# A conditioned two-block kernel on eight cores: norm rows made by TensorE, no weight rounding on POOL, a product taken pair by pair, one POOL step per quantisation

## The chip, the cores and the metric

The kernel runs on the 8 cores of one Trainium2 chip, one launch, no traffic between the cores: each core takes 2 of the 16 batches. The time is the device time of the slowest core in microseconds (us). The engines of a core are TensorE (PE in the rows, PEld for its weight loads), VectorE (DVE), ScalarE (ACT), GpSimd (POOL) and SyncE (SP), which issues all loads and stores of this kernel.

## The reference

Two blocks follow each other on x of 16 x 256 x 256. `silu`, `sigmoid`, `softmax` and `gelu` are the usual ones.

```python
def L0(x, t, c, ...):                        # block L0
    cond = concat([t, c]) @ Wc + bc
    a1, g1, be1, a2, g2, be2 = split(cond, 6)
    h = layernorm(x, ln1_g, ln1_b) * (1 + g1) + be1
    Q, K, V = h @ Wq + bq, h @ Wk + bk, h @ Wv + bv
    x = x + a1 * (softmax(Q K' / sqrt(256)) @ V)
    h = layernorm(x, ln2_g, ln2_b) * (1 + g2) + be2
    h = gelu(gelu(h @ W1 + b1) @ W2 + b2)
    return x + a2 * h

def bitlinear(x, w, nw, b=0):                # block L1's product
    xn = x * rsqrt(mean(x**2) + 1e-8) * nw
    s = 127 / clip(max|xn|, 1e-5)
    xq = round(xn * s) / s                   # a row of integers and a scale
    ws = 1 / clip(mean|w|, 1e-5)
    wq = clip(round(w * ws), -1, 1) / ws     # ternary weights
    return xq @ wq.T + b

def L1(x, c, ...):
    h = bitlinear(silu(c), wa0); gate, up = split(bitlinear(h, wa1), 2)
    h = bitlinear(silu(gate) * up, wa2); h = bitlinear(h, wa3, ba3)
    params = bitlinear(rmsnorm(h, wr), wa4, ba4)       # 6 rows of 256 per batch
    s1, sc1, gm1, s2, sc2, gm2 = split(params, 6)
    mx = layernorm(x) * (1 + sc1) + s1
    i, f = bitlinear(mx, wi, ni), sigmoid(bitlinear(mx, wf, nf))
    o = scan(silu(i) * (1 - f), f)                     # h[t] = f[t] h[t-1] + i[t]
    o = rmsnorm(o, gn) * silu(bitlinear(mx, wg, ng))
    x = x + gm1 * bitlinear(o, wo, no)
    m = layernorm(x) * (1 + sc2) + s2
    gate, up = split(bitlinear(m, wm1, nm1), 2)
    return x + gm2 * bitlinear(silu(gate) * up, wm2, nm2)
```

## The kernel before

Names with `:0` and `:1` up to the end of block L0 are the two batches of a core, 256 tokens each, as two tiles of 128 partitions. In block L1 a unit is 128 tokens by 256 features, so there are four (`:0` to `:3`; units 0 and 1 are batch 0). What each engine does is one table of names, `ORDER`; every engine walks the whole table and carries out the entries that it owns, in that order, each of which waits on semaphores for its inputs. So an entry that waits holds all later entries of its engine.

Block L0 is fp32: `xn1T`, `hT`, `k_mm`, `q_mm`, `v0_mm`, `v1_mm`, `s_mm`, `exp`, `probT_mm`, `av_mm`, `x2` are the attention, `xn2T`, `h2T`, `up0` to `up3` with `g0` to `g3`, `down0`, `down1`, `gelu2`, `gate2`, `back`, `x3` the MLP. The conditioning of L0 is `cond_mm0`, `cond_mm1` (a product with the two halves of Wc) and what follows.

Beside it runs L1's conditioning: `ada0` to `ada5`, five ternary layers and a norm on two vectors per core. Each weight needs the sum of its absolute values (`abs_...`, on ScalarE or VectorE), the mean over the partitions (`sum`, `mean`), a rounding with it (`round_...`, fp32 to int16, line 1227 on VectorE, 690 on ScalarE, 583 on POOL) and the limits of -1 and 1 (`tern_...`, `t0` to `t11`, VectorE). wa4 has 1,536 x 1,536 weights: twelve chunks of 128 rows (`abs_a0` to `a11`), whose mean is `mean4`, and twelve pieces of a pair of chunks by one half of the columns (`round_r0` to `r11`, `t0` to `t11`). `ada5_mm0` multiplies the first half of wa4's columns after t0 to t5, `ada5_mm1` the second after t6 to t11 (72 matmuls each, line 1714). `ada5_y` scales the result, `spread` copies it to all partitions by TensorE, `rows` copies that to SBUF: six rows per batch, scales and shifts of L1.

In L1 a unit goes: `ln3_moments`, `mx_a`, `mx_b` (VectorE), `z_i`, `z_f`, `z_g` (POOL, times the norm rows), `am` (VectorE, largest magnitude), `sq_a` (ScalarE, sum of squares, line 783), `a_rstd` (POOL, lines 591 to 599: add epsilon, power -1/2, product with the weights' means, product with the root), `scales_ifg` (VectorE, lines 943 to 952: dx, dq, qs), `round`, transposes `qT`, `int`, products `yi`, `yf`, `yg`, then `si`, `th`, `sg`, `forget`, `scan`, `ob`, `vv`, quantisation o and `yo`, `gate_o`, `x4`; then the same pattern with `my`, quantisation m, `gates`, `val`, `silu`, `u0`, `u1`, quantisation u, `y_mm`, `gate_u`, `x5`, `store`. So a core makes 16 quantisations: a, o, m and u of four units.

The norm rows (ni, nf, ng, gn, no, nm1, nm2: 2,560 values) and two bias rows are loaded as full tiles, the same on all 128 partitions: `load_rows` (1,280 KB) and `load_bcv` (256 KB). The loads stand in one queue in the order of the table; those of wa4's pairs 4 and 5 (`load_p4`, `load_p5`) wait for `cond_mm1`, since they take Wc's place, those of wm1 and wm2 for `x2` of batch 1.

## Time and profile before

| | us |
|---|---|
| runs shown (3) | 188.75, 189.05, 189.33; median 189.05 |
| the profiled execution, run | 187.86 |
| its span, slowest core (core 2) | 186.1 |
| spans of the cores, least and most | 180.9, 186.1 |
| granted TensorE clock of the cores | 0.794 to 0.825 |

| engine | busy us | share of the span |
|---|---|---|
| TensorE | 135.6 | 73% |
| VectorE | 123.9 | 67% |
| ScalarE | 109.8 | 59% |
| POOL | 94.1 | 51% |

The shares are means over stages with different limits. 27.09 MB are moved, nearly all before 93 us. "Releaser" in a row is what ended the engine's idle time before it.

### The profile page before, as it was taken

To read this page: it belongs to the slowest core of one execution; us is meant where nothing else is said; L and a number is where in the kernel's file an instruction comes from. 1 tells how busy PE (TensorE), PEld (TensorE's weight loads), DVE (VectorE), ACT (ScalarE), POOL (GpSimd) and SP (SyncE) were. 2 spreads that over 40 slices of the span, in tenths; PEclk is the share of its full clock that TensorE was granted. 3 is DMA by queue.
4 is the path that set the end of the run, shared out by engine and by line. 5 is a ranking of instruction groups with operands and counts; after the bars stand their busy time and mean duration, and the time that the engine had idled before them with its cause. 6 is when DMAs were issued, how large, how long until landed. Compare 5 with 4: busy or idle time off the path is not lost. (4 is left out here: it accounts for less than half of the span.)

```text
span 186.1 us, 2669 instructions; the slowest of 8 cores (180.9 to 186.1 us)
## 1 busy us (share of the span) xinstructions
PE 135.6 (73%) x777; PEld 89.5 (48%) x779; DVE 123.9 (67%) x355; ACT 109.8 (59%) x207; POOL 94.1 (51%) x177
## 2 busy tenths in 40 slices
...
GB/s 50 263 347 284 336 329 353 322 306 314 348 356 328 303 347 144 0 306 298 350 9 0 4 0 0 4 0 0 4 0 0 0 4 30 28 0 2 0 0 56
DMA packets 5390, 27.09 MB, mean 146 GB/s; under 512 B 640, under 2 KB 1152, under 8 KB 3712
## 3 DMA queue, kind: packets, MB, share of 16 engines
...
## 5 line engine op out<-in xcount | busy, mean ns | idle before, releaser
L683 ACT ACTIVATE tern_wm<-arena 128x1536 bf16<-128x1536 f32 (+5 forms) x17 | 25.0, 1470 | 3.7 <-DMA arena<-wm_dram 2.2
L1501 PE MATMUL bank<-arena,w 128*128 128x256 f32 x64 | 18.0, 441 | 1.9 <-ACT arena L720 1.3
L1394 PE MATMUL bank<-identh,arena 128*128 128x128 f16 x72 | 10.2, 273 | 9.9 <-ACT arena L833 9.6
L1646 PE MATMUL bank<-arena,feat 128*2 128x512 f32 (+1 forms) x32 | 13.5, 581 | 4.2 <-DMA arena<-Wc_dram 4.2
L1501 PEld LDWEIGHTS bank<-arena,w 128*128 128x128 f32 x64 | 13.8, 223 | 5.4 <-issue 1.7
L1594 PE MATMUL bank<-tern_wm,arena 128*128 128x512 bf16 x30 | 13.1, 558 | 3.7 <-ACT arena L792 2.3
L1512 PE MATMUL bank<-arena,w 128*128 128x256 f32 x64 | 14.3, 382 | 1.3 <-ACT arena L767 1.3
L1394 PEld LDWEIGHTS bank<-identh,arena 128*128 128x128 f16 x72 | 6.1, 118 | 15.8 <-ACT arena L833 13.3
L1512 PEld LDWEIGHTS bank<-arena,w 128*128 128x128 f32 x64 | 12.0, 190 | 3.0 <-ACT arena L767 0.9
L534 POOL TENSOR_SCALAR ada_ve_b<-ada_ss_b 128x2 f32<-128x2 f32 x6 | 1.1, 191 | 24.0 <-DVE ada_ss_b L1286 24.0
L697 ACT ACTIVATE cond_rows<-bank 2x512 f32<-2x512 f32 (+1 forms) x4 | 1.7, 472 | 18.2 <-PE bank L1646 18.2
L561 POOL TENSOR_TENSOR ln_ve<-ln_mv,eps_ln 128x2 f32<-128x2 f32 x4 | 1.0, 249 | 21.7 <-DVE ln_mv L901 21.7
L609 POOL TENSOR_TENSOR arena<-arena 128x512 f32<-128x512 f32 x2 | 3.2, 1622 | 16.4 <-DVE arena L1185 16.2
L1192 DVE TENSOR_REDUCE absum<-arena 128x1 f32<-128x1536 f32 (+1 forms) x5 | 10.8, 2166 | 0.0
L690 ACT ACTIVATE arena<-arena,winv 128x1536 int16<-128x1536 f32 (+1 forms) x6 | 10.5, 1784 | 0.3 <-DVE winv L1211 0.3
L1433 PE MATMUL bank<-arena 128*128 128x256 f32 x32 | 9.7, 454 | 0.7 <-ACT arena L756 0.7
L1646 PEld LDWEIGHTS bank<-arena,feat 128*2 128x2 f32 x32 | 2.8, 92 | 14.1 <-issue 12.6
L783 ACT ACTIVATE arena<-arena 128x256 bf16<-128x256 f32 (+1 forms) x12 | 7.5, 625 | 3.3 <-DVE arena L923 1.7
L618 POOL TENSOR_TENSOR arena<-arena,rows 128x256 f32<-128x256 f32 x12 | 9.0, 766 | 0.5 <-DVE arena L923 0.5
L1405 PE MATMUL bank<-tern_wm,arena 128*128 128x256 bf16 x32 | 5.8, 343 | 4.3 <-DVE arena L1041 2.4
L1227 DVE TENSOR_SCALAR arena<-arena,winv 128x1536 int16<-128x1536 f32 (+3 forms) x8 | 8.7, 1096 | 0.1
L1400 PE MATMUL bank<-ident,arena 128*128 128x128 f32 x24 | 6.2, 361 | 3.3 <-DVE arena L1062 1.7
...
## 6 DMA issues: line engine op xcount, KB each, us to landing
...
rows<-rows_dram SPq DMA_DIRECT2D x1, 1280.0 KB, 16.6
...
```

Source lines behind the costliest of these rows:

```text
L618: gp.tensor_tensor(z3[j][b.p], mx[b.p], nrow[("ni", "nf", "ng")[j]], ALU.mult).then_inc(s["z3_ready"], 1)
L683: sc.activation(weight_junk[:, 2 * H * C - size:2 * H * C], x, ACT.Abs, accum_out=absum[:, j:j + 1]).then_inc(s["absum_act"], 1)
L690: sc.activation(out, place, ACT.Copy, scale=winv[:, j:j + 1]).then_inc(s["rounded_act"], 1)
L783: sc.activation(junk[k][b.p], src(b), ACT.Square, scale=scale, accum_out=ss[:, column_of(b)]).then_inc(s[ready], 1)
L1192: ve.tensor_reduce(absum[:, j:j + 1], summand(n), AX.X, ALU.add, apply_absolute_value=True).then_inc(s["absum_dve"], 1)
L1227: ve.tensor_scalar(out, place, winv[:, j:j + 1], None, ALU.mult).then_inc(s["rounded_dve"], 1)
L1394: last = te.transpose(unit_bank(b, which).bitcast(f16)[:, a * P:(a + 1) * P], zh[:, (first + a) * P:(first + a + 1) * P, 0], identh[:, :])
L1433: last = te.matmul(bank[bk_][:, j * D:(j + 1) * D], xT[:, k, j * P:(j + 1) * P], w[:, k, :], start=k == 0, stop=k == K - 1)
L1501: last = te.matmul(bank[3 - q % 2][:, m * S:(m + 1) * S], w1[:, k, (2 * q + m) * P:(2 * q + m + 1) * P], h2T[:, k, :], start=k == 0, stop= ...
L1512: last = te.matmul(bank[3][:, c * S:(c + 1) * S], w2[:, k, c * P:(c + 1) * P], g[:, k, :], start=k == 0, stop=k == HC - 1)
L1594: last = te.matmul(unit_bank(b, which), qTm[b.p][:, k * P:(k + 1) * P], tern["wm1"][:, k, col:col + 512], start=k == 0, stop=k == C - 1)
L1646: last = te.matmul(bank[bk_][0:NB, 0:hi - lo], tcT[:, k * NB:(k + 1) * NB], wc[:, k, 3 * D * h + lo:3 * D * h + hi], start=k == 0, stop=k ...
```

## The change

- *Norm rows.* The rows and the bias rows are loaded once, as 6 partitions of 512 values (`row_source`), right after the features. Six fp32 matmuls of one row each with a one-hot column of the identity, widened to 128 columns, copy them to all partitions in PSUM (`norm_mm0`, `norm_mm1`), ScalarE copies them to SBUF (`norm_rows0`, `norm_rows1`), and gn is negated and scaled there. The two loads of 1,280 and 256 KB and VectorE's `negated_gn` go.
- *Rounding.* The six roundings of POOL (wi, wf, wg, wo, r6, r11) are VectorE's.
- *wa4's product.* `m0` to `m11`: each takes one pair of chunks for one half of the columns, 12 matmuls, as soon as that pair's ternary is made, into columns of its own; `ada5_y` sums the six pairs by one reduction.
- *Quantisation.* The sum of squares takes one more column, a constant that stands for epsilon, so POOL's part is one power. VectorE makes the reciprocal of it as the floor, then dx and, now ahead of dq, qs.
- *PSUM operands.* `mx_a` and `my_a` write PSUM, `mx_b` and `my_b` read it; `si` stays in PSUM for `forget`. `yg` goes to the other bank and waits for fT in place of si; the wait for sg moves from `ipT_mm` to `ob`.
- *Loads.* x of batch 0 first; wa2, wa3 and x of batch 1 ahead of Wc's second half; pairs p0, p1, p4, p5; chunks 6 and 7 of wa4 as two loads (`a7`, `a6`); wm2 and wm1 with a semaphore each.
- *Order.* The whole table is new.

```diff
+            def norm_mm(h):
+                def part(_):
+                    pe.wait_ge(s["rows_loaded"], 16)
+                    for k, bk_ in ROW_PLACES[h]:
+                        last = te.matmul(bank[bk_][:, :], ident[0:ROW_CHUNKS, k:k + 1].broadcast_to([ROW_CHUNKS, P]), row_source[:, :],
+                                         start=True, stop=True)
+                    last.then_inc(s["row_mm"], 1)
...
-                 "act": in_order("round_", ["wa3", "r0", "r2", "r4", "r8", "r10", "wm2"]),
-                 "pool": in_order("round_", ["wi", "wf", "wg", "wo", "r6", "r11"])}
+                 "act": in_order("round_", ["wa3", "r0", "r2", "r4", "r8", "r10", "wm2"])}
...
-                gp.tensor_tensor(q["ve"][:, col], q["ss"][:, col], eps[:, 0:1], ALU.add).then_inc(ready, 1)
-                wait(pool, ready, b, 1, 3)
-                gp.tensor_tensor(q["r"][:, col], q["ve"][:, col], neg_half[:, 0:1], ALU.pow).then_inc(ready, 1)
-                wait(pool, ready, b, 2, 3)
-                if k == "a":
-                    if b.i == 0:
-                        pool.wait_ge(s["wmean_ifg_ready"], 1)
-                    gp.tensor_tensor(q["rw"][:, :, b.p], q["r"][:, col].broadcast_to([P, 3]), wmean_ifg[:, :], ALU.mult)
-                gp.tensor_tensor(q["fl"][:, col], q["ve"][:, col], q["r"][:, col], ALU.mult).then_inc(ready, 1)
+                gp.tensor_tensor(q["r"][:, col], q["ss"][:, col], neg_half[:, 0:1], ALU.pow).then_inc(ready, 1)
...
+                root, floor = q["r"][:, p:p + 1], q["floor"][:, p:p + 1]
+                wait(dve, s[f"q{k}_r"], b)
+                floors[0] += 1
+                made = floors[0]
+                ve.reciprocal(floor, root).then_inc(s["floors"], 1)
                 wait(dve, s[f"q{k}_am"], b, J, J)
...
-                ve.scalar_tensor_tensor(out=q["dx"][:, :, p], in0=q["am"][:, :, p], scalar=1.0 / 127.0,
-                                        in1=q["fl"][:, p:p + 1].broadcast_to([P, J]),
-                                        op0=ALU.mult, op1=ALU.max).then_inc(steps_, 1)
+                dve.wait_ge(s["floors"], made)
+                dx, qs, dq = (q[n][:, p, :] for n in ("dx", "qs", "dq"))
+                ve.tensor_scalar(dx, q["am"][:, p, :], floor, 1.0 / 127.0, ALU.max, ALU.mult).then_inc(steps_, 1)
                 wait(dve, steps_, b, 1, 3)
+                ve.reciprocal(qs, dx).then_inc(steps_, 1)
                 if J == 1:
-                    ve.scalar_tensor_tensor(out=q["dq"][:, :, p], in0=q["dx"][:, :, p], scalar=step, in1=q["r"][:, p:p + 1],
+                    ve.tensor_scalar(dq, dx, root, step, ALU.mult, ALU.mult).then_inc(steps_, 1)
+                else:
+                    if b.i == 0:
+                        dve.wait_ge(s["wmean_ifg_ready"], 1)
+                    ve.scalar_tensor_tensor(out=dq, in0=dx, scalar=root, in1=wmean_ifg[:, :],
                                             op0=ALU.mult, op1=ALU.mult).then_inc(steps_, 1)
...
-                ve.scalar_tensor_tensor(out=out[b.p], in0=src, scalar=LN[k][1][:, b.p, 0:1], in1=rows[:, 1, :],
+                ve.scalar_tensor_tensor(out=shifted(b, k), in0=src, scalar=LN[k][1][:, b.p, 0:1], in1=rows[:, 1, :],
...
-                    pe.wait_ge(s["wtern4"], PAIRS * (h + 1))
+                    h, pair = divmod(n, PAIRS)
                     pe.wait_ge(s["ada_q"], 5)
+                    pe.wait_ge(s["wtern4"], T_ORDER.index(f"t{n}") + 1)
```

POOL, from the end of block L0's second norm to the first unit's quantisation, before (`L583` rounds weights, `L547` and `L549` are the root of the third norm, `L618` multiplies by a norm row, `L591` to `L599` are the quantisation's root):

```order
L583 TENSOR_SCALAR tern_wg<-arena1,winv 128x512
L583 TENSOR_SCALAR arena1<-arena1,winv 128x1536
L547 TENSOR_TENSOR ln3_ve<-ln3_mv,eps_ln34 128x1
L549 TENSOR_TENSOR ln3_rstd<-ln3_ve,neg_half 128x1
L547 TENSOR_TENSOR ln3_ve<-ln3_mv,eps_ln34 128x1
L549 TENSOR_TENSOR ln3_rstd<-ln3_ve,neg_half 128x1
L618 TENSOR_TENSOR arena1<-arena1,rows 128x256 x3
L591 TENSOR_TENSOR qa_ve<-qa_ss,eps_D 128x1
L593 TENSOR_TENSOR qa_r<-qa_ve,neg_half 128x1
L598 TENSOR_TENSOR qa_rw<-qa_r,wmean_ifg 128x3
L599 TENSOR_TENSOR qa_fl<-qa_ve,qa_r 128x1
```

The same place of POOL now, from the end of the second norm (`L590`) on:

```order
L590 TENSOR_SCALAR arena0<-arena0,ln2_rstd,ln2_shift 128x256 x2
L563 TENSOR_TENSOR ln3_ve<-ln3_mv,eps_ln34 128x1
L565 TENSOR_TENSOR ln3_rstd<-ln3_ve,neg_half 128x1
L626 TENSOR_TENSOR arena1<-arena1,rows 128x256
L607 TENSOR_TENSOR qa_r<-qa_ss,neg_half 128x1
L563 TENSOR_TENSOR ln3_ve<-ln3_mv,eps_ln34 128x1
L565 TENSOR_TENSOR ln3_rstd<-ln3_ve,neg_half 128x1
L626 TENSOR_TENSOR arena1<-arena1,rows 128x256 x4
```

No weight is rounded ahead of the third norm's root, and a quantisation has one row in place of four.

TensorE, from the down product of batch 0 (`L1512`) to batch 1's up product (`L1501`), before (`L1714` is wa4's product, `L1413` a transpose of block L0, `L1632` a sum over the partitions, `L1733` the spreading of wa4's result):

```order
L1512 MATMUL bank3<-arena0,w12 128x256 x16
L1714 MATMUL bank7<-ada_aq,arena1 128x2 x72
L1413 MATMUL bank2<-ident,arena0 128x128 x4
L1632 MATMUL bank0<-absum,ones 128x4
L1413 MATMUL bank2<-ident,arena0 128x128 x4
L1501 MATMUL bank3<-arena0,w12 128x256 x4
L1501 MATMUL bank2<-arena0,w12 128x256 x4
L1733 MATMUL bank4<-ident,ada_rows0 128x128 x4
L1733 MATMUL bank5<-ident,ada_rows0 128x128 x2
```

The same place now (`L1556`, `L1774`, `L1678`, `L1455`, `L1795` and `L1545` in the same roles):

```order
L1556 MATMUL bank3<-arena0,w12 128x256 x16
L1774 MATMUL bank7<-ada_aq,arena1 128x2 x72
L1678 MATMUL bank0<-absum,ones 128x4
L1455 MATMUL bank2<-ident,arena0 128x128 x4
L1795 MATMUL bank4<-ident,ada_rows0 128x128 x4
L1795 MATMUL bank5<-ident,ada_rows0 128x128 x2
L1455 MATMUL bank2<-ident,arena0 128x128 x4
L1795 MATMUL bank6<-ident,ada_rows0 128x128 x4
L1795 MATMUL bank7<-ident,ada_rows0 128x128 x2
L1545 MATMUL bank3<-arena0,w12 128x256 x4
```

Both spreadings of the first half's rows moved ahead of batch 1's up product; the 72 matmuls of wa4 are now six groups with a wait each.

VectorE at the end of the program, the quantisation of the last unit's u, before (`L932` is the largest magnitude, `L943` to `L952` the scales, `L1041` and `L1079` the integers and the gated result):

```order
L932 TENSOR_REDUCE qu_am<-arena1 128x1
L943 SCALAR_TENSOR_TENSOR qu_dx<-qu_am,qu_fl 128x1
L948 SCALAR_TENSOR_TENSOR qu_dq<-qu_dx,wstep,qu_r 128x1
L952 RECIPROCAL qu_qs<-qu_dx 128x1
L1041 TENSOR_SCALAR arena1<-bank3 128x512
L1079 SCALAR_TENSOR_TENSOR arena1<-bank0,qu_dq,arena1 128x256
L1079 SCALAR_TENSOR_TENSOR arena1<-bank2,qu_dq,arena1 128x256
```

The same place now:

```order
L963 TENSOR_REDUCE qu_am<-arena1 128x1
L975 RECIPROCAL qu_floor<-qu_r 128x1
L982 TENSOR_SCALAR qu_dx<-qu_am,qu_floor 128x1
L984 RECIPROCAL qu_qs<-qu_dx 128x1
L986 TENSOR_SCALAR qu_dq<-qu_dx,qu_r,wstep 128x1
L1121 SCALAR_TENSOR_TENSOR arena1<-bank0,qu_dq,arena1 128x256
L1081 TENSOR_SCALAR arena1<-bank3 128x512
L1121 SCALAR_TENSOR_TENSOR arena1<-bank2,qu_dq,arena1 128x256
```

One row is added per quantisation, and qs changed places with dq.

## Rows read from the trace of the kernel before

**Rows 1.** Busy time by stage, core 2: us from:to, length; engines; clock, DMA share, GB/s

```profile
76.30:87.50 11.20, 9.75 (x110) 8.43 (x110) 9.67 (x20) 9.37 (x14) 5.46 (x7) 1.00 0.73 219
87.50:113.30 25.80, 22.22 (x105) 18.68 (x106) 20.33 (x52) 18.54 (x32) 23.73 (x24) 0.87 0.19 79
113.30:156.00 42.70, 28.64 (x217) 17.45 (x218) 37.92 (x108) 31.99 (x80) 35.05 (x70) 0.73 0.00 1
156.00:186.10 30.10, 15.65 (x65) 6.25 (x64) 15.53 (x40) 11.66 (x22) 12.22 (x24) 0.56 0.05 18
```

**Rows 2.** Timeline, instructions at stage bounds: start, us, instruction; idle before it, releaser

```profile
76.12 0.16 DVE L1211 RECIPROCAL winv<-wmean 128x1 f32<-128x1 f32 x1
...
112.59 0.69 DVE L1015 TENSOR_TENSOR arena<-bank,arena 128x512 f32<-128x512 f32 x1 [0.56 <-PE bank L1413]
```

**Rows 3.** Timeline up to 60 us, and the page's GB/s in 40 slices

```profile
11.38 8.14 PE L1646 MATMUL bank<-arena,feat 128*2 128x512 f32 x16 [4.19 <-DMA arena<-Wc_dram]
...
28.64 5.32 PE L1646 MATMUL bank<-arena,feat 128*2 128x512 f32 x16
...
53.40 3.78 PE L1426 MATMUL bank<-arena,wk 128*128 128x256 f32 x8 [0.48 <-ACT arena L720]
...
59.90 0.84 ACT L731 ACTIVATE arena<-bank,bq_scaled 128x256 f32<-128x256 f32 x2 [3.42 <-issue]
...
GB/s 50 263 347 284 336 329 353 322 306 314 348 356 328 303 347 144 0 306 298 350 9 0 4 0 0 4 0 0 4 0 0 0 4 30 28 0 2 0 0 56
```

**Rows 4.** Timeline from 77 to 102 us, and the page's landing time of the rows

```profile
77.97 0.43 SPq L477 DMA_DIRECT2D rows<-rows_dram  x1
...
rows<-rows_dram SPq DMA_DIRECT2D x1, 1280.0 KB, 16.6
...
93.60 3.62 ACT L683 ACTIVATE tern_wm<-arena 128x4096 bf16<-128x4096 f32 x1
...
98.64 0.88 ACT L812 ACTIVATE arena<-bank 128x512 f32<-128x512 f32 x2
...
101.87 2.46 POOL L618 TENSOR_TENSOR arena<-arena,rows 128x256 f32<-128x256 f32 x3
```

**Rows 5.** Timeline at 95 us, POOL's rounding of r11 and VectorE's ternary of wg

```profile
94.99 4.15 POOL L583 TENSOR_SCALAR arena<-arena,winv 128x1536 int16<-128x1536 f32 x1
95.04 4.25 DVE L1235 TENSOR_SCALAR tern_wg<-tern_wg 128x512 bf16<-128x512 int16 x1 [2.99 <-POOL tern_wg L583]
```

**Rows 6.** VectorE's groups by line from 100 us on: busy us, mean ns; idle before

```profile
L923 DVE SCALAR_TENSOR_TENSOR arena<-arena,ln_rstd 128x256 f32<-128x256 f32 x8 | 3.8, 476 | 1.0 <-POOL ln_rstd L549 0.8
...
L1227 DVE TENSOR_SCALAR tern_wm<-arena,winv 128x4096 int16<-128x4096 f32 x1 | 2.6, 2620 | 0.0
...
L1071 DVE SCALAR_TENSOR_TENSOR arena<-bank,so_r,arena 128x256 f32<-128x256 f32 x4 | 1.9, 478 | 0.2 <-POOL so_r L549 0.2
...
L948 DVE SCALAR_TENSOR_TENSOR qm_dq<-qm_dx,wstep,qm_r 128x1 f32<-128x1 f32 x4 | 1.7, 416 | 0.1
...
L943 DVE SCALAR_TENSOR_TENSOR qa_dx<-qa_am,qa_fl 128x3 f32<-128x3 f32 x4 | 1.5, 367 | 0.0
L1235 DVE TENSOR_SCALAR tern_wm<-tern_wm 128x4096 bf16<-128x4096 int16 x1 | 1.2, 1194 | 0.0
...
L1227 DVE TENSOR_SCALAR arena<-arena,winv 128x1536 int16<-128x1536 f32 x1 | 1.0, 1000 | 0.0
...
L1235 DVE TENSOR_SCALAR tern_wm<-tern_wm 128x2048 bf16<-128x2048 int16 x1 | 0.9, 853 | 0.0
...
L952 DVE RECIPROCAL qm_qs<-qm_dx 128x1 f32<-128x1 f32 x4 | 0.6, 153 | 0.0
...
L1235 DVE TENSOR_SCALAR tern_wi<-tern_wi 128x512 bf16<-128x512 int16 x1 | 0.3, 284 | 0.0
```

**Rows 7.** Timeline from 176 us: the root of quantisation u, unit 3, and VectorE's dx

```profile
176.02 0.19 POOL L591 TENSOR_TENSOR qu_ve<-qu_ss,eps_H 128x1 f32<-128x1 f32 x1 [1.91 <-ACT arena L783]
176.29 0.55 POOL L593 TENSOR_TENSOR qu_r<-qu_ve,neg_half 128x1 f32<-128x1 f32 x1
...
176.92 0.19 POOL L599 TENSOR_TENSOR qu_fl<-qu_ve,qu_r 128x1 f32<-128x1 f32 x1
177.25 0.16 DVE L943 SCALAR_TENSOR_TENSOR qu_dx<-qu_am,qu_fl 128x1 f32<-128x1 f32 x1 [0.30 <-POOL qu_fl L599]
```

More of the change, by code:

```diff
@@ L30 @@
-ln3_moments:1 t6 up2:1 rows00 round_r10 g2:1 up3:1 sum3 ln3_rstd:0 tern_wg round_r9 g3:1 mx_a:0 ln3_rstd:1 t7 mx_b:0 down0:1
-weight_steps sq_a:0 mean3 z_i:0 t8 z_f:0 negated_gn z_g:0 am_i:0 tern_wf mx_a:1 a_rstd:0 am_f:0 mx_b:1 down1:1 t9 sq_a:1 am_g:0
-round_wm2 z_i:1 output_steps scales_ifg:0 z_f:1 z_g:1 am_i:1 am_f:1 round_i:0 gelu2:1 a_rstd:1 tern_wo t10 spread01 qT_i:0
-am_g:1 t11 round_f:0 gate2:1 round_wi round_g:0 ln3_rstd:2 qT_f:0 back:1 int_f:0 int_i:0 rows01 qT_g:0 x3:1 int_g:0 tern_wi
```

321 lines of the change are left out of this document (183 added, 138 removed).

## The prediction

> **What bounds the kernel now.** I read the page first: no engine is busy over 73% of the span, so no single engine is the bound and the stages must be told apart. Then the busy time of each engine by stage [rows 1], two of the instructions that part the stages [rows 2], and the order of time inside each stage.
>
> Up to 76.3 us, where the mean of wa4 is known, the second batch's attention is waiting work: its first product ran at the half clock (3.78 us for a product that, like all the fp32 ones, halves in time at the full clock), ScalarE stood idle 3.42 us before qT of batch 1, and its sums of absolute weights came after that, back to back [rows 3]. From 76.3 to 87.5 us everything is busy: 32 products of down, 12 roundings of wa4. From 87.5 to 113.3 us POOL is busy 23.7 of 25.8 us, VectorE 20.3 [rows 1], but VectorE's share holds one instruction of 4.25 us that takes 0.28 us elsewhere. From 113.3 to 156.0 us VectorE is busy 37.9 of 42.7 us (89%), POOL 35.1, ScalarE 32.0: VectorE is the bound of that stage. The last 30.1 us are the chain of units 2 and 3 through the L1 MLP, with VectorE at half: there latency counts.
>
> **The change, part by part, against the profiled run: span 186.1 us, run 187.86 us, so 1.8 us lie around the span; the median of the runs shown, 189.05 us, is 1.2 us above that run. I apply the difference to the median.**
>
> 1. *Norm rows by TensorE.* Removed: 1.28 MB of rows and 0.26 MB of bcv. The rows' load was issued at 77.97 us and its median time to landing is 16.6 us by the page, so 94.6 us; its first user, z_i of unit 0, ran at 101.87 us [rows 4]. So it costs nothing now; but it would hold unit 0 at 94.6 us once the rest is earlier, so its removal is a condition of part 4. Added: six fp32 products of 512 columns and seven copies. A bare price: the first condition product is 16 such matmul records in 8.14 us [rows 3], eight instructions of 512 and 256 columns, so at most 1.4 us each for the full width; six make 8 us, seven copies some 4. They lie before 12 us, when TensorE has nothing but one small product until 11.38 us and ScalarE nothing until 19.56. Cost 0 to +1 (x of batch 0 is now loaded ahead of Wc's half, 0.26 MB, 0.8 us at the rates of [rows 3]); against that the array has worked before the condition product, which then may take 5.32 us as its twin did [rows 3], 0 to -2.8. I take 0.
>
> 2. *New order up to wa4's mean.* ScalarE's sum of a8 moves ahead of qT of batch 1 and cond_mm1 moves from ahead of v1 of batch 0 to behind ada1_mm. The first fills 1.7 us of a 3.42 us hole, the second lets batch 0's scores start some 3 to 5 us earlier (cond_mm1 took 5.32 us, [rows 3]) and pays it behind them. Bounds 0 and -5; nearest the hole itself, **-3.0**. Late next are the loads. Behind cond_mm1 waits SyncE's queue: loads p4, p5, w1, p2, a7, a6, w2, wi to wo, in this order. Ahead of p4 are 12.2 MB, which by the rates [rows 3] last until 42 us; I put cond_mm1's end at 42 to 45 us; a6 lands at 65 us without a hole, and its sum is needed at 73 us minus the gain. So 5 us of slack cover it.
>
> 3. *76.3 to 87.5 us.* ada5_y0 (five small steps, 1.1 us) and the rounding of r6 (1.0 us [rows 6]) come ahead of x3 of batch 0; out of it go x2 and ln2_moments of batch 1 (now before the mean). wa4's product pair by pair puts its 72 matmuls into holes behind down1 instead of waiting for all six ternaries. **+0.7** (bounds -0.5, +2).
>
> 4. *87.5 to 113.3 us.* Gone from POOL: six roundings, of which two are 4.2 us each; the second ran from 94.99 us, and VectorE's ternary of wg, issued at 95.04 us, ended with it after 4.25 us instead of 0.28 [rows 5, 6]. Rows of unit 0 were ready only at 99.5 us [rows 4]; now they follow x3 of batch 0 directly, since ada5_y0 and spread00 stand ahead. So units 0 and 1 start some 10 us earlier, and the stage ends when x3 of batch 1 does. TensorE: its up products stood behind the sum of wm1 on ScalarE (3.62 us at 93.60 us, which waited for both loads of one group) [rows 4]; the order keeps this sum ahead of g0, so some 3 us of the hole stay. VectorE: busy 20.3; minus 4.0 (stall), 0.8 (negated_gn), 2.3 (ada5_y0), 0.5 (output_steps); plus four roundings of 512 elements at 0.5 (half of the row for 1,536, an estimate from [rows 6]), r11 1.0, ternary of wi 0.3, round_wm1 2.6, tern_wm1 1.2, tern_wm2 0.9, scales of unit 1 and int_f 0.8, two reciprocals 0.4: 21.9 us. At VectorE's 89% that is 24.6 us, **-1.2** (bounds -4, if the roundings hide in TensorE's holes, and +2, if each meets POOL).
>
> 5. *113.3 to 156.0 us.* VectorE, the bound: minus what moved forward, 2.6 + 1.2 + 0.9 + 0.3 (weights) + 0.8 (scales of unit 1, int_f) + 0.5 (quantisation o of unit 3, moved behind): 6.3 us; plus nine reciprocals with the wait for their own result at 0.2 each (0.15 for one [rows 6], and a step behind it), 0.35 for a reduction and output_steps. 37.9 - 6.3 + 2.15 = 33.8, at 89% 38.1: **-4.6** (bounds -6.5 and -1).
>
> PSUM operands: mx_b and my_b read the shifted row from PSUM, forget reads si there. Rows with a PSUM input take 478 ns, the same form from SBUF alone 476 [rows 6]: 0. What it may give is fewer meetings with POOL; small steps show them: qa_dx 367 ns and qm_dq 416 ns in the mean against 160 ns for one undisturbed [rows 6, 7]. I leave it in the bounds.
>
> The Trainium skill (VectorE: DVE Perf Modes, section on the TRN2 errata) gives a VectorE operation a fixed 120 cycles from PSUM against 58 from SBUF; for the twelve operations that would be an estimated 0.8 us more, and the sum would read -7.9 instead of -8.7. By the rows above this trace does not agree, and the sum goes without it.
>
> 6. *156.0 us to the end.* POOL's three steps behind the sum of squares (from 176.02 to 177.11 us) become one of 0.55 us, and VectorE's first step came 0.14 us behind them at 177.25 us [rows 7]. Now the reciprocal of the root comes in between, and qs ahead of dq. For quantisation u of unit 3: dx at 177.2 instead of 177.25 because the maximum ends at 176.95; qs 0.15 earlier. For m of unit 2, 0.8 (dq took 0.58 ahead of qs there). Against it quantisation o of unit 3 now stands in this stage, 0.7 of VectorE, beside idle time. **-0.6** (bounds -2, +1).
>
> Sum: -3.0 + 0.7 - 1.2 - 4.6 - 0.6 = **-8.7**; span 177.4, the profiled run 179.2, the median 180.3.
>
> **Rivals.**
> - *R1: nothing before 76.3 us.* The loads behind cond_mm1 come late, or TensorE's half clock lasts. For it: cond_mm1 now stands behind s_mm and ada1_mm, and at the half clock takes 8.1 us. Against: 5 to 8 us of slack. Part 2 is 0: 183.3.
> - *R2: the move of the weights to VectorE buys nothing.* Stage 4 becomes VectorE's and each rounding meets one of POOL's new products; part 4 is +2 instead of -1.2: 183.5. For it: the meeting in [rows 5]. The Trainium skill (SBUF — State Buffer, "Who interferes with whom") says that a VectorE operation in a two-port mode, or with two SBUF inputs, and a POOL operation exclude each other for the whole instruction; by that rule R2 is what happens, and [rows 5] agree with it. Against: POOL's operations are now 0.7 us, not 4.2.
> - *R3, slower: the quantisations cost VectorE more than all the rest gives.* Each of the 16 now makes a reciprocal and up to two tensor_scalar on it in a row, and POOL works at 82% beside them. If each of the 32 small steps meets POOL's 0.7 us in full, they take 0.7 instead of some 0.3: +13 us, less 1 for the tail where nothing meets: 192. It decides at a mean of 0.57 us a step. Against: reciprocals take 153 ns with hardly a spread and steps with one input came off at 0.14 to 0.2 us in places.
> - *R4: more than forecast.* TensorE keeps the full clock through batch 1's attention, -5 in part 2, and VectorE's stage is filled over 93%: 176.5.
> - *R5: the change doesn't do what it says.* The pair-wise product and the early rows are there, but unit 0's product rows wait for something else (its scales need the means of wi to wg and abs sums on ScalarE), so units 0 and 1 start no earlier: then part 5's work comes back later, about -5 in all: 184.
>
> **How the numbers follow.** Forecast 0.42, R1 0.14, R2 0.12, R3 0.05, R4 0.17, R5 0.08; 0.02 for the rest. The likeliest gives 180.3. For 8 in 10 the range reaches from R4's side, 175.5, past R5, 185.5. A change below about 0.3% (0.6 us) can't be told from none here: faster 0.93, same 0.02, slower 0.05.
>
> **What will show it.** winv of wa4 (76.12 us before) at 72 to 74 us; the first L1 step mx_a of unit 0 (100.14 us before) at 87 to 90 us; no VectorE instruction of the 512-element ternaries over 0.6 us; x3 of batch 1 (112.59 us before) at 107 to 111 us; ln4_moments of unit 2 (156 us before) at 146 to 150 us; from there to the end 29 to 30 us. If x3 of batch 1 comes earlier but the first x4 of unit 2 does not, part 5 failed; if DMA shows a hole between 40 and 50 us and a6's sum waits for it, R1 holds; if small steps of L982 and L986 take over 0.5 us in the mean, R3.

## The result and the profile after

The changed kernel takes 180.61 us in the median of 4 runs (179.98 to 181.21), the kernel before 189.19 (188.75 to 190.12) beside it: ratio 0.954, 95% interval 0.949 to 0.959, 8.6 us. Beside the experiments below the same file gave 0.962 (0.956 to 0.968) and 0.957 (0.951 to 0.963), 7.1 and 7.8 us, on two chips. In some executions the cores of one die show a lower granted clock and the run is longer: the ratios leave those executions out, the medians do not, and for two of the runs below there is no ratio.

A program on eight cores is timed by its slowest, and TensorE's granted clock differs from core to core (0.852 to 0.882 here); so from here on stage points are means over the eight cores of one profiled execution. The changed kernel's points came again within 0.2 us in a second execution and within 0.5 in a third; smaller differences are not read. Points are starts: of the reciprocal for wa4's mean, of x3 of batch 0 and 1, of ln4_moments of unit 2; the last line is the mean span.

```
                    before   after    stage: before  after  change  forecast
winv of wa4          74.06   75.13           74.06   75.13   +1.1    -3.0
x3 of batch 0        84.75   87.02           10.69   11.89   +1.2    +0.7
x3 of batch 1       110.07  110.13           25.32   23.11   -2.2    -1.2
ln4_moments, unit 2 153.46  147.32           43.39   37.19   -6.2    -4.6
span                183.45  176.88           29.99   29.56   -0.4    -0.6
```

Sum -6.6 in the mean; from the slowest core before (186.1) to the slowest now (178.0) it is -8.1, against -8.7 forecast. The two differ by the cores: winv came at 76.12 us in the core the prediction reads [rows 2], but at 72.4 to 73.4 in four of the eight; now it is 74.6 to 75.9 in all.

Busy time by stage of core 1, in the order PE, weight loads, VectorE, ScalarE, POOL, then clock, DMA share and GB/s (answers to [rows 1]):

```profile
75.98:88.10 12.12, 11.27 (x117) 10.05 (x118) 9.89 (x20) 11.23 (x16) 2.43 (x4) 0.91 0.89 303
88.10:111.40 23.30, 22.42 (x168) 19.79 (x168) 21.91 (x62) 19.26 (x36) 8.06 (x12) 0.90 0.00 1
111.40:149.00 37.60, 23.56 (x147) 14.34 (x144) 33.49 (x117) 28.05 (x73) 28.11 (x49) 0.80 0.02 5
149.00:178.00 29.00, 16.26 (x72) 7.55 (x72) 16.19 (x45) 12.82 (x23) 10.61 (x16) 0.62 0.04 14
```

POOL fell from 23.7 to 8.1 us in the second stage shown and from 35.1 to 28.1 in the third. VectorE has 21.9 and 33.5 us there; the prediction had worked out 21.9 and 33.8.

The start of the program, timeline of core 1 (start, us, instruction; idle before it and what ended it):

```profile
4.08 5.46 PE L1712 MATMUL bank<-row_source,ident 6*128 6x512 f32 x6 [4.08 <-DMA row_source<-rows_dram]
...
10.22 5.48 PE L1712 MATMUL bank<-row_source,ident 6*128 6x512 f32 x6
...
17.46 7.06 PE L1693 MATMUL bank<-arena,feat 128*2 128x512 f32 x16 [1.54 <-ACT rows L718]
...
27.86 3.63 PE L1470 MATMUL bank<-arena,wk 128*128 128x256 f32 x8
...
40.11 5.32 PE L1693 MATMUL bank<-arena,feat 128*2 128x512 f32 x16
```

Three norm products take 5.46 us, not the 4.2 that 1.4 us each would give. The second three and their copies hold the first condition product until 17.46 us (11.38 before, [rows 3]), and k of batch 0 until 27.86. The queue of SyncE, and what waits for its loads:

```profile
33.92 12.34 SPq L503 DMA_DIRECT2D arena<-wa_dram  x4
46.30 0.43 SPq L489 DMA_DIRECT2D w<-W_dram  x1
...
73.35 1.48 ACT L689 ACTIVATE tern_wm<-arena 128x1536 bf16<-128x1536 f32 x1 [1.26 <-DMA arena<-wa_dram]
...
76.12 7.17 PE L1556 MATMUL bank<-arena,w 128*128 128x256 f32 x32 [0.74 <-DMA w<-W_dram]
```

The page's GB/s in 40 slices of the span:

```profile
GB/s 51 282 305 298 373 327 293 189 304 298 224 309 260 331 341 314 331 370 280 123 0 0 4 0 0 4 0 4 0 0 0 4 0 31 29 0 0 0 29 29
```

The slices of 189 and 224 GB/s are the holes: SyncE waits for wa1's rounding and then for the second condition product. Their slack is used up in half of the cores: a6's sum waits for its load in four of the eight, 0.42 to 1.26 us, which is 0.4 in the mean.

More is lost around it. In the mean, k of batch 1 starts at 51.9 us (52.3 before), and from there to winv it is 23.2 us (21.7 before). The product k itself, core 3 before and core 1 now:

```profile
51.26 1.99 PE L1426 MATMUL bank<-arena,wk 128*128 128x256 f32 x8 [0.34 <-ACT arena L720]
...
52.51 3.27 PE L1470 MATMUL bank<-arena,wk 128*128 128x256 f32 x8
```

It took 1.99 us in four of the eight cores before and 3.25 to 3.78 in the others, one of which [rows 3] show; now it takes 3.22 to 3.78 in all eight. The mean granted clock from there to winv is 0.86 to 0.94; before it was 0.90 to 1.00, and 1.00 in those four cores.

VectorE where unit 0 begins, and the end of the chain (answers to [rows 5] and [rows 7]):

```profile
90.52 0.49 DVE L947 SCALAR_TENSOR_TENSOR bank<-arena,ln_mv 128x256 f32<-128x256 f32 x1 [0.73 <-DVE ln_mv L936]
...
97.48 0.15 DVE L975 RECIPROCAL qa_floor<-qa_r 128x1 f32<-128x1 f32 x1
97.74 0.47 DVE L982 TENSOR_SCALAR qa_dx<-qa_am,qa_floor 128x3 f32<-128x3 f32 x1
...
99.20 0.28 DVE L1281 TENSOR_SCALAR tern_wg<-tern_wg 128x512 bf16<-128x512 int16 x1
...
168.17 0.55 POOL L607 TENSOR_TENSOR qu_r<-qu_ss,neg_half 128x1 f32<-128x1 f32 x1 [1.98 <-ACT arena L805]
...
168.95 0.15 DVE L975 RECIPROCAL qu_floor<-qu_r 128x1 f32<-128x1 f32 x1
169.24 0.21 DVE L982 TENSOR_SCALAR qu_dx<-qu_am,qu_floor 128x1 f32<-128x1 f32 x1
```

Unit 0 starts 9.6 us earlier on the slowest core (90.52 against 100.14; 8.5 in the mean of the cores), wg's ternary takes 0.28 us instead of 4.25, and the first use of a root is a reciprocal.

VectorE's groups from 90 us on, busy us and mean ns behind the bar (answers to [rows 6]):

```profile
L947 DVE SCALAR_TENSOR_TENSOR bank<-arena,ln_mv 128x256 f32<-128x256 f32 x8 | 3.9, 489 | 1.0 <-DVE ln_mv L936 0.7
L954 DVE SCALAR_TENSOR_TENSOR arena<-bank,ln_rstd,arena 128x256 f32<-128x256 f32 x8 | 3.8, 481 | 0.7 <-POOL ln_rstd L565 0.4
...
L982 DVE TENSOR_SCALAR qa_dx<-qa_am,qa_floor 128x3 f32<-128x3 f32 x4 | 1.2, 289 | 0.5
...
L986 DVE TENSOR_SCALAR qm_dq<-qm_dx,qm_r,wstep 128x1 f32<-128x1 f32 x4 | 1.0, 255 | 0.0
...
L982 DVE TENSOR_SCALAR qm_dx<-qm_am,qm_floor 128x1 f32<-128x1 f32 x4 | 0.9, 214 | 0.5
```

The shifted rows read from PSUM (L954) take 481 ns, from SBUF 476 before; L986 takes 255 ns for quantisation m, where its forerunner took 416; for o and u the forerunner took 220, and L986 takes 255 to 256.

### The profile page after: what moved, and what is told of

It is laid out like the page before. It is cut to its first block, busy times and chain, and to the rows that moved or that the text cites. A ratio compares the mean times of both kernels' runs of the same rounds, so it can differ in the third digit from the quotient of the medians.

```text
span 177.9 us, 2721 instructions; the slowest of 8 cores (175.4 to 178.0 us)
## 1 busy us (share of the span) xinstructions
PE 137.8 (77%) x789; PEld 90.0 (51%) x791; DVE 124.1 (70%) x386; ACT 111.5 (63%) x213; POOL 68.1 (38%) x133
## 4 chain that ended last, share of the span: by engine, by line
PE 34%; DVE 18%; DMA 16%; issue 15%; ACT 7%; POOL 5%; SPq 2%; POOLq 0%; DVEq 0%; ACTq 0%
DMA w<-W_dram 15%; PE bank L1556 8%; PE bank L1693 7%; PE bank L1712 6%; PE bank L1447 2%; PE bank L1470 2%; DVE arena L1273 2%; SPq L503 2%; DVE ln_st L933 2%; PE bank L1436 2%; PE bank L1795 1%; DVE arena L1102 1%; DVE arena L1155 1%; DVE qu_am L963 1%; DVE bank L947 1%
## 5 line engine op out<-in xcount | busy, mean ns | idle before, releaser
L1545 PE MATMUL bank<-arena,w 128*128 128x256 f32 x64 | 15.1, 385 | 1.5 <-ACT arena L788 1.4
L1556 PE MATMUL bank<-arena,w 128*128 128x256 f32 x64 | 15.0, 395 | 1.4 <-DMA w<-W_dram 1.0
L1638 PE MATMUL bank<-tern_wm,arena 128*128 128x512 bf16 x30 | 11.9, 508 | 3.7 <-DVE arena L1155 1.6
L1556 PEld LDWEIGHTS bank<-arena,w 128*128 128x128 f32 x64 | 12.4, 196 | 3.4 <-DMA w<-W_dram 1.1
L1545 PEld LDWEIGHTS bank<-arena,w 128*128 128x128 f32 x64 | 11.8, 190 | 3.5 <-issue 1.8
L1712 PE MATMUL bank<-row_source,ident 6*128 6x512 f32 x12 | 10.9, 1078 | 2.9 <-DMA row_source<-rows_dram 2.9
L1273 DVE TENSOR_SCALAR arena<-arena,winv 128x1536 int16<-128x1536 f32 (+3 forms) x10 | 10.8, 1082 | 0.8 <-ACT arena L696 0.7
L563 POOL TENSOR_TENSOR ln_ve<-ln_mv,eps_ln 128x1 f32<-128x1 f32 x8 | 2.2, 280 | 21.8 <-DVE ln_mv L936 21.7
L1795 PE MATMUL bank<-ident,ada_rows 128*128 128x128 f32 x48 | 8.5, 344 | 1.1 <-ACT arena L835 0.6
L814 ACT ACTIVATE arena<-bank 128x256 bf16<-128x256 f16 (+1 forms) x16 | 7.0, 436 | 3.0 <-PE bank L1436 2.9
L1795 PEld LDWEIGHTS bank<-ident,ada_rows 128*128 128x128 f32 x48 | 7.6, 246 | 1.8 <-DVE ada_rows L1402 1.1
L1477 PE MATMUL bank<-arena 128*128 128x256 f32 x32 | 7.8, 388 | 0.4 <-issue 0.3
```

The source lines that it names most:

```text
L1273: ve.tensor_scalar(out, place, winv[:, j:j + 1], None, ALU.mult).then_inc(s["rounded_dve"], 1)
L1545: last = te.matmul(bank[3 - q % 2][:, m * S:(m + 1) * S], w1[:, k, (2 * q + m) * P:(2 * q + m + 1) * P], h2T[:, k, :], start=k == 0, stop= ...
L1556: last = te.matmul(bank[3][:, c * S:(c + 1) * S], w2[:, k, c * P:(c + 1) * P], g[:, k, :], start=k == 0, stop=k == HC - 1)
L1638: last = te.matmul(unit_bank(b, which), qTm[b.p][:, k * P:(k + 1) * P], tern["wm1"][:, k, col:col + 512], start=k == 0, stop=k == C - 1)
L1712: last = te.matmul(bank[bk_][:, :], ident[0:ROW_CHUNKS, k:k + 1].broadcast_to([ROW_CHUNKS, P]), row_source[:, :], start=True, stop=True)
L1795: last = te.matmul(bank[ROW_BANKS[h][b][at // 512]][:, at % 512:at % 512 + P], ada_rows[h][:, m, b:b + 1].broadcast_to([P, P]), ident[:, : ...
```

## The experiments

Ten variants of the changed kernel, and the changed kernel itself twice more. Stage points and spans are means over the cores of the profiled execution; a ratio is against the kernel before, run beside it on the same chip.

```
                    winv   x3:0   x3:1   ln4:2   span    median  ratio (95%)
changed            75.13  87.02  110.13  147.32  176.9   180.61  0.954 (.949-.959)
after_again        75.06  86.86  110.25  147.45  176.9   181.30  0.962 (.956-.968)
after_third        75.27  86.96  110.54  147.73  176.8   180.51  0.957 (.951-.963)
split_rows         73.07  85.06  108.45  145.76  175.3   181.10  0.948 (.938-.959)
undo_rows          72.82  84.48  108.60  145.74  175.1   181.11  0.957 (.947-.966)
early_cond1        79.98  91.61  114.80  151.82  181.3   185.79
loads_first        79.14  90.97  114.73  151.85  181.4   185.29  0.979 (.970-.988)
split_loads        78.62  90.26  112.81  149.81  179.4   185.07  0.979 (.970-.988)
split_w1           74.89  86.53  109.20  146.27  175.8   180.83  0.960 (.954-.965)
split_w1_behind    73.30  85.45  108.46  145.68  175.5   179.32  0.954 (.948-.959)
quant_pool         75.39  87.39  111.61  151.36  181.2   184.94  0.976 (.963-.989)
sbuf               75.04  86.68  109.77  146.82  176.4   182.45
pool_rounds        75.47  90.20  121.64  158.88  188.2   191.58  1.020 (1.015-1.026)
```

The ratios' intervals are as wide as the differences of the split kernels; the stage points tell them apart.

**Yardstick, twice.** The changed file itself.

> The changed kernel once more, as the yardstick for the three others of this chip: 0.954 of the kernel before (0.949 to 0.959), winv of wa4 at 76 us.

> The changed kernel again as the yardstick of this chip: mean of the spans 176.9 within 0.3, winv of wa4 at 75.1 in the mean.

The stage points came as expected. The first ratio, 0.962, is above the 0.949 to 0.959 expected, with an interval that overlaps it.

**Norm rows.** Three chunks left on TensorE (norm_mm1 and norm_rows1 leave the order), three by DMA behind wm1's load:

```diff
-ROW_PLACES = (((5, 0), (0, 1), (1, 2)), ((2, 4), (3, 5), (4, 6)))
+ROW_PLACES = (((5, 0), (0, 1), (1, 2)),)
+                sp.dma_start(rows[:, 4 * D:], t["late"]).then_inc(s["rows_loaded"], 16)
```

> Only three of the six norm row chunks are made by TensorE (bias, ni and nf, ng and gn); the other three (no, nm1, nm2, 0.79 MB) come by DMA behind the load of wm1, when the queue has nothing else. Theory A (the second three fp32 products, 5.48 us at the half clock, hold the first condition product, and with it batch 0 and the second half of the loads): the condition product starts at about 12 us instead of 17.46, k of batch 0 at 23 instead of 27.86, the hole of the DMA engines between 31 and 36 us goes, winv of wa4 comes at 72.5 to 73.5 us instead of 75.98, and the median falls by 2.5 to 3 us (0.939 of the kernel before). Theory B (the loads behind the second condition product alone set wa4's mean): that product moves by 2 us at most, winv at 74 to 75, the median falls by 1 to 1.5 us (0.947). Theory C (TensorE is full from 52.5 us on, so an earlier batch 0 is only waiting longer): winv within 0.5 us of 75.98, 0.952 to 0.954.

Core 5 of it, start of the program, then ScalarE's sum of a6:

```profile
3.93 5.45 PE L1715 MATMUL bank<-row_source,ident 6*128 6x512 f32 x6 [3.93 <-DMA row_source<-rows_dram]
...
12.69 7.74 PE L1696 MATMUL bank<-arena,feat 128*2 128x512 f32 x16 [1.28 <-DMA arena<-Wc_dram]
...
24.30 1.94 PE L1473 MATMUL bank<-arena,wk 128*128 128x256 f32 x4 [0.16 <-ACT arena L744]
...
70.87 1.49 ACT L692 ACTIVATE tern_wm<-arena 128x1536 bf16<-128x1536 f32 x1 [1.52 <-DMA arena<-wa_dram]
```

The condition product starts at 12.1 us in the mean instead of 16.7, winv at 73.07 instead of 75.13, and all later points keep 1.6 to 2.1 us. Theory A holds in kind; in size it is 2.1, not 2.5 to 3, and a6's sum still waits for its load, in seven of the eight cores (1.1 us in the mean). B and C are refuted by winv, which comes earlier than either allows; the ratio, 0.948, is B's, but its interval holds A's as well. k of batch 1 starts at 49.5 us instead of 51.9.

All rows by DMA, `load_bcv` ahead of g1's load and all of `rows` ahead of wm2's, gn negated on VectorE:

> All norm rows and the bias rows by DMA as in the kernel before (1.54 MB more to move), no product on TensorE for them; the rows' load stands ahead of wm2's and wm1's, and gn is negated on VectorE. Theory A: the condition product starts at 11.5 to 12 us and takes 8 us as in the kernel before (TensorE has not worked ahead of it), winv of wa4 at 73 to 74 us, but the loads of wm2 and wm1 land 4 us later, which sum of wm1 (92 us) still meets in time; 0.943 to 0.947. Theory B: the 0.26 MB of bias rows ahead of everything cost 0.8 us, winv 75 to 76; 0.954 to 0.958. Theory C: winv at 76, 0.955 to 0.960.

winv at 72.82: the same gain, and near theory A in the stage points, though the ratio is 0.957 and not 0.947. Moving 1.54 MB more cost less than the six products, their copies and the waits on them (mean span 175.1 against 176.9).

**The second condition product**, `cond_mm1` moved ahead of `v1_mm:0`, nothing else:

> One entry of the order moved: TensorE does the second condition product ahead of v of batch 0 instead of behind wa1's product, as in the kernel before. Theory B: SyncE's queue behind it (p4, p5, w1, p2, a7, a6, w2) is released at 39 instead of 46.3 us, the hole of the DMA engines at 45 to 49 us goes, a6's sum comes without its 1.26 us of waiting: winv at 74.5 to 75, 0.948. Theory A and C: what is won on the loads is lost on batch 0, whose scores come 5 us later; winv 76 to 78, 0.954 to 0.962.

Slower by 4.9 us at winv and 4.4 in the span. a6's sum no longer waits for its load, but batch 0's scores come some 5 us later, and k of batch 1 starts at 56.9 instead of 51.9. Part of it is TensorE's clock (core 1; the last line is the changed kernel's, core 1):

```profile
48.11 0.61 PE L1731 MATMUL bank<-ada_hsq,ones 128*128 128x14 f32 x2 [3.09 <-DVE ada_hsq L1324]
...
50.47 3.78 PE L1477 MATMUL bank<-arena 128*128 128x256 f32 x8
...
46.99 1.99 PE L1477 MATMUL bank<-arena 128*128 128x256 f32 x8
```

After a wait of 3.09 us the same product takes 3.78 us instead of 1.99, and from 52 to 64 us the granted clock is 0.68 in the mean of the cores, against 0.84. In this order the product's late place is worth 4.9 us, the clock included; theory B alone is refuted, A and C said up to 78 for winv and it is 80.

**SyncE's queue.** `load_w1` ahead of `load_p0` and `load_p2` ahead of `load_p4`:

> The changed kernel with SyncE's queue in another order: w1 ahead of the first two pairs of wa4 (which wait for wa1's rounding at 33.9 us) and pair 2 ahead of pairs 4 and 5 (which wait for the second condition product, 45 us). Nothing else moves. Theory B (the two holes of the DMA engines make a6 and w2 late, and these set wa4's mean and the down product): the holes at 31 to 36 and 45 to 49 us go, a6's sum starts without its wait of 1.26 us and the down product of batch 0 without its 0.74; mean over the cores of winv of wa4 at 73.8 to 74.4 us instead of 75.1, the mean of the eight spans 175.6 to 176.2 instead of 176.9. Theory C (TensorE is full from 52 us on and nothing else counts): winv 75.1, spans 176.9.

Core 3, timeline:

```profile
57.81 1.48 ACT L689 ACTIVATE tern_wm<-arena 128x1536 bf16<-128x1536 f32 x1 [2.08 <-DMA arena<-wa_dram]
...
63.11 1.48 ACT L689 ACTIVATE tern_wm<-arena 128x1536 bf16<-128x1536 f32 x1 [3.00 <-DMA arena<-wa_dram]
...
66.26 1.00 ACT L741 ACTIVATE arena<-bank,mod_shift,mod_scale 128x256 f32<-128x256 f32 x2
...
67.41 1.97 PE L1545 MATMUL bank<-arena,w 128*128 128x256 f32 x8 [3.49 <-ACT arena L741]
```

Both theories miss. The holes are filled, but ScalarE sums a8 and a10 (pairs 4 and 5) early in its order, and these now come behind pair 2: it waits 2.08 and 3.00 us, the modulation of batch 0's h2T stands behind them, and TensorE waits 3.49 us for that. With the split rows winv is at 78.62 against 73.07 without the new queue, so its theories miss as well:

> Both edits together: three norm row chunks by DMA behind wm1 (which gave winv at 73.07 and a mean span of 175.2 us), and SyncE's queue in the new order. Theory A with B: in that run the down product still waited 1.7 us for w2, which goes; winv at 72.0 to 72.5 us, x3 of batch 0 at 83 to 83.5 us instead of 85.06, mean of the spans 173.3 to 174, median about 178. Theory C: as without the queue's new order, 175.2.

So w1 alone was moved, first ahead of the first pairs (winv 74.89, between theory B's 72.8 and rival H's 78), then behind them:

> Three norm row chunks by DMA behind wm1, and in SyncE's queue w1 alone moved ahead of the first pairs of wa4; pair 2 stays behind pairs 4 and 5, whose sums ScalarE wants first. Theory B, mended (a hole of the DMA engines is worth its length only if what fills it is not wanted before what it is put ahead of): ScalarE's sums of a8 and a10 wait no longer than in the split kernel, the down product's wait of 1.7 us for w2 goes; mean over the cores of winv of wa4 at 72.0 to 72.8 us, of x3 of batch 0 at 83.2 to 84.0 instead of 85.06, of the spans 173.5 to 174.5 instead of 175.2 (the changed kernel: 176.9). Rival H (any byte put ahead of the pairs of wa4 delays a sum that ScalarE wants in order): as in the run that moved pair 2 too, winv at 78 and spans near 179.

> The split kernel (three norm row chunks by DMA behind wm1) with w1 moved between the first two pairs of wa4 and the pairs that wait for the second condition product: behind what ScalarE wants at 41 us, and into the stretch in which SyncE waits. Theory B: the sum of the first pair waits 1 us as in the split kernel and not 2.7 to 3.4 as with w1 ahead of it, TensorE does not fall to the half clock there, and a6 and w2 come 2 to 3 us earlier; mean over the cores of winv of wa4 at 72.0 to 72.8 us (split kernel 73.07), of x3 of batch 0 at 83.2 to 84.2 (85.06), of the spans 173.6 to 174.4 (split kernel 174.8, changed kernel 176.9). Rival H (the pairs behind w1 land later and ScalarE waits for them in its order ahead of batch 1's modulation): winv at 74 to 75, spans 175.5 to 177.

Ahead of them the first pair's sum waits 3.43 us (core 5), TensorE waits for ScalarE's copy behind it and does the next product at a granted clock of 0.54:

```profile
43.00 1.48 ACT L692 ACTIVATE tern_wm<-arena 128x1536 bf16<-128x1536 f32 x1 [3.43 <-DMA arena<-wa_dram]
...
45.11 3.60 PE L1480 MATMUL bank<-arena 128*128 128x256 f32 x8 [1.64 <-ACT arena L780]
```

Behind them this goes, but the wait moves to a10 (core 2, 2.61 us):

```profile
40.35 1.48 ACT L692 ACTIVATE tern_wm<-arena 128x1536 bf16<-128x1536 f32 x1 [0.73 <-DMA arena<-wa_dram]
...
58.30 1.48 ACT L692 ACTIVATE tern_wm<-arena 128x1536 bf16<-128x1536 f32 x1 [2.61 <-DMA arena<-wa_dram]
```

winv at 73.30, no better than the split kernel's 73.07: theory B is not borne out, rival H is, in part. In each of the four orders of the queue that were tried some sum waits for its load. Its 179.32 us (179.14 to 179.97) are the lowest median of all; against its own kernel before it is 0.954, as the changed kernel was. Taking three or all of the row products away again is what betters the changed kernel, by 1.4 to 1.8 us of the mean span (175.1 to 175.5 against 176.9); in the time of the slowest core its intervals overlap with the changed kernel's.

**Quantisation.** POOL's three steps again (copy, power, product), no reciprocal on VectorE:

```diff
+gp.tensor_tensor(q["ve"][:, col], q["ss"][:, col], eps_col["zero"][:, 0:1], ALU.add)
+gp.tensor_tensor(q["r"][:, col], q["ve"][:, col], neg_half[:, 0:1], ALU.pow)
+gp.tensor_tensor(q["floor"][:, col], q["ve"][:, col], q["r"][:, col], ALU.mult)
-ve.reciprocal(floor, root)
```

> The changed kernel with POOL's three steps for a quantisation's root again (a copy by adding zero, the power, the product that is the floor) and without VectorE's reciprocal for it; all else, the order too, as changed. Theory D (the prediction's sizes): in the stage that VectorE bounds, from x3 of batch 1 to ln4_moments of unit 2 (37.2 us in the mean over the cores), each of the 14 or so reciprocals costs about 0.2, so taking them away gives 1.5 to 2 us, and POOL's 2 x 0.19 more steps cost nothing; in the tail (29.6 us) the chain becomes longer by 0.3 to 0.4 us a quantisation for four in a row, +0.5 to +1. Sum -1.0. Theory E (a quantisation's latency counts in both stages, and POOL's small steps meet VectorE): the stage grows by 0.5 to 2, the tail by 1: sum +1.5 to +3.

Core 3, POOL at the start of VectorE's stage:

```profile
113.50 0.19 POOL L563 TENSOR_TENSOR ln_ve<-ln_mv,eps_ln 128x1 f32<-128x1 f32 x1 [9.94 <-DVE ln_mv L943]
...
116.05 0.19 POOL L610 TENSOR_TENSOR qa_ve<-qa_ss,eps_zero 128x1 f32<-128x1 f32 x1
116.31 0.55 POOL L612 TENSOR_TENSOR qa_r<-qa_ve,neg_half 128x1 f32<-128x1 f32 x1
116.94 0.26 POOL L614 TENSOR_TENSOR qa_floor<-qa_ve,qa_r 128x1 f32<-128x1 f32 x1
117.16 0.72 POOL L641 TENSOR_TENSOR arena<-arena,rows 128x256 f32<-128x256 f32 x1
```

From the first line to 126.6 us POOL has no wait at all, though it is idle for some 0.08 us between the small steps (116.05 + 0.19, then 116.31). The stage from x3 of batch 1 to ln4_moments of unit 2 takes 39.8 us instead of 37.2, with VectorE less busy and POOL more (the third and the last of the five engines):

```profile
112.00:151.80 39.80, 26.71 (x179) 16.17 (x174) 32.12 (x106) 28.82 (x73) 31.88 (x68) 0.68 0.01 1
```

This +2.6 us is in every core (39.5 to 39.9 against 36.7 to 37.5): theory E in kind, above its 2 for this stage; D has the wrong sign. POOL's waits there sum to 4.0 us, against 7.0 in the changed kernel (core 1), so POOL is nearer to full. The edit makes POOL fuller and a quantisation's chain longer at once, and no run separates the two.

The span is 4.3 longer, but the rest of it is not shown to be the edit's. Of it 0.4 lies ahead of x3 of batch 0, where no such quantisation has run, 0.3 in the tail, and the 1.1 of the stage between comes from four cores whose granted clock was 0.794 to 0.810 over the run: they took 24.8 to 25.5 us there, the other four 22.9 to 23.5, 23.2 in the mean and 23.1 in the changed kernel.

**PSUM operands.** `shifted` gives the SBUF tile again, in place:

```diff
-            bk_, at = SHIFTED_AT[b.i]
-            return bank[bk_][:, at:at + D]
+            return (mx, my)[k - 3][b.p]
```

> The changed kernel with the shifted rows of mx and my (16 VectorE instructions) in SBUF again, in place, instead of in PSUM. Theory D (no price either way, 478 against 476 ns): mean of the spans 176.9 within 0.4. Theory F (from PSUM VectorE has a larger fixed cost): 0.5 to 0.8 us faster without. Theory G (two SBUF inputs exclude POOL for the whole instruction, one from PSUM does not): POOL's instructions of that stretch grow by up to 0.5 us where they meet, 1 to 2 us slower.

The span is 0.5 lower, of which 0.3 lie ahead of x3 of batch 0, where no such instruction has run yet. Theory F's 0.5 is met in the sum and not in the instructions: L949, which reads SBUF here, takes 481 ns, as L954 did from PSUM, and L942 takes 481 where L947 took 489. Theory G is refuted too: POOL's products with a norm row take 802 and 724 ns against 794 and 728. So theory D: no price that can be told. The Trainium skill (VectorE: DVE Perf Modes, section on the TRN2 errata) gives a VectorE operation a fixed 120 cycles from PSUM against 58 from SBUF, for the eight reads taken back an estimated 0.5 us; the trace does not agree.

**Roundings.** `wi`, `wf`, `wg`, `wo`, `r6`, `r11` from VectorE's list to POOL's again, order as changed:

> The changed kernel with the six roundings (wi, wf, wg, wo, and the halves r6 and r11 of wa4) on POOL again, at the places the new order gives them; quantisation, rows and order as changed. Theory D (the prediction's sum: the move is worth the stall of 4 us and costs VectorE 3 us of small roundings): x3 of batch 1 1 to 2 us later (110.2 in the mean now), the rest as it is; spans 178 to 179. Theory I (POOL's roundings, 15 us of them at 1.6 and 4.2 us each, now stand between unit 0's and unit 1's product rows, which started 10 us earlier): unit 0's scales come 6 to 8 us later, x3 of batch 1 2 to 4 us later and the stage behind it grows by 2 or more, since units 0 and 1 are then late in it; spans 181 to 184. Theory R2 (the move bought nothing): spans 176.9 or less.

Core 2, POOL, VectorE and TensorE:

```profile
81.92 4.71 POOL L600 TENSOR_SCALAR arena<-arena,winv 128x1536 int16<-128x1536 f32 x1 [4.23 <-DVE arena L1276]
...
101.34 4.16 POOL L600 TENSOR_SCALAR arena<-arena,winv 128x1536 int16<-128x1536 f32 x1
105.49 1.41 POOL L627 TENSOR_TENSOR arena<-arena,rows 128x256 f32<-128x256 f32 x2
...
81.66 5.38 DVE L1291 TENSOR_SCALAR arena<-arena 128x1536 bf16<-128x1536 int16 x3
...
106.24 0.42 DVE L966 TENSOR_REDUCE qa_am<-arena 128x1 f32<-128x256 f32 x1 [8.25 <-POOL arena L627]
...
87.19 0.46 PE L1777 MATMUL bank<-ada_aq,arena 128*128 128x2 bf16 x12 [3.15 <-DVE arena L1291]
```

+11.3 us in the span, and 2.0% (1.5 to 2.6) slower than the kernel before. Theory I in kind, above its bound of 184; but all of it comes up to x3 of batch 1 (11.5 us later, not 2 to 4), and the stage behind does not grow (37.2 us, as in the changed kernel). Two costs show: three ternaries of 0.55 us each take 5.38 us beside POOL's rounding of 4.71, so the lock that [rows 5] show delays x3 of batch 0 by 3.2; and VectorE waits 8.25 us for a product row that stands behind r11 in POOL's queue. R2 is refuted, in this order of the table. That VectorE in a two-port mode and POOL exclude each other for a whole instruction is what the Trainium skill says (SBUF — State Buffer, "Who interferes with whom"); the trace agrees, 5.38 us beside 4.71.

## Why the prediction came out near, and where it missed

- **Part 1, cost 0: missed.** 2.1 us (split_rows). The step that failed is "at most 1.4 us each" with "they lie before 12 us": a product takes 1.82, six end at 15.7, and four later steps of TensorE were given waits on them. The condition product did not fall to 5.32 but took 7.5 in the mean (7.6 before).
- **Part 2, -3.0: missed.** Change to winv +1.1; without part 1's cost it would be about -1.0 (73.07 against 74.06). Up to k of batch 1 the forecast gain is there once three norm products are gone: 49.5 us in split_rows against 52.3 before, -2.8. Most of it is lost again behind that, where 21.7 us became 23.5 (23.2 in the changed kernel), a stretch that the prediction expected to shrink by filling the hole ahead of qT of batch 1 (3.42 us on the core that it reads, 1.23 on core 3). One failed step there is "5 us of slack cover it": a6's sum waits, 0.4 us in the mean, and 1.1 in split_rows. That slack was read with batch 0 where it stood, and the norm products moved it 5 us later; but as the wait stays in split_rows, they are not all of it. Another is the clock: k of batch 1 at the half clock was read from a core that had it, four of the eight did not, and now the product is slow in all, 0.8 us in the mean. So R1 came in part, with both of its conditions; what else lengthens the stretch is open. The moved condition product does earn its place (4.9 us, early_cond1).
- **Part 3, +0.7:** +1.2, within its bounds. No run takes the pair-wise product back, so its own price is not shown.
- **Part 4, -1.2:** -2.2, sign right. The term that was mis-sized is the 89%: VectorE's busy time came out as worked out (21.9), but it fills 94% of the stage. TensorE fills it as well (22.4 of 23.3 us). That POOL's roundings are gone is worth most here: with them back the stage takes 31.4 us in the mean, not 23.1 (pool_rounds).
- **Part 5, -4.6:** -6.2. VectorE's busy time is right again (33.5 against 33.8). The failed step is that VectorE alone bounds the stage: the prediction kept its 89% and gave POOL no price. In [rows 1] POOL was 35.05 us busy in 42.7, and its timeline has waits of 4.2 us in all between 114.1 and 156; the rest are gaps between small dependent steps. The prediction charged the quantisation edit as a cost of nine reciprocals, 1.8 us, where its undoing costs 2.6 us of this stage although VectorE is less busy. That POOL bounded the stage together with VectorE fits this; that its fullness counts, and not the latency of its three steps, is argued and not shown. The rest of the gain, the work moved forward, was not tested. If the two add up, it gave some 3.6 us of the 6.2, where the prediction has 6.7 for it (6.3 less 0.35, at 89%): so part 5 holds two misses of opposite sign.
- **Part 6, -0.6:** -0.4, as said.
- **R3** is refuted: over the kinds of quantisation L982 takes 214 to 289 and L986 255 to 256 ns in the mean, against the 570 from which it decides. **R2** and **R5** are refuted by pool_rounds and by unit 0's start. **R4** did not come: the granted clock of batch 1's attention fell, as said, and VectorE fills 89% of its stage (33.5 of 37.6 us).

By part, measured less forecast is +4.1 up to winv, +0.5, -1.0, -1.6 and +0.2: in the mean of the cores -6.6 came and not -8.7. The slowest core before was 2.7 us above the mean of its cores, the slowest now 1.1 above, which makes it -8.1. That the forecast of 180.3 us met 180.61 is luck: misses of opposite sign, and a baseline read from the slowest core.
